# The first block of a fused recurrent layer: order of its mixed inputs, dense products and fillers

## What was changed

In step -1 the mixed inputs, the dense products and the fillers get another order and other buffers. Before: W and V mixed together, v and z, K and R mixed together, decay, k, G mixed, r, the next block's transposes, c02_0, g, h, c1v_0. Now: K and W together, R alone, k and z, decay, r with V's mix inside, G's mix, v, g with the next block's transposes inside, c02_0, h, c1v_0. The mixed input of R gets the tile `yT`, which is otherwise first used in step 1. The fillers are counted anew, in step 0 too (ahead of `mixWV`, `kv0` and `A0`). The weights are loaded in the order of use. Steps 0 to 17 keep their order.

```diff
+FIRST_TURNS = {"mixK": 0, "mixW": 1, "mixR": 2, "mixV": 3, "mixG": 4}
...
-BANK_FIRST = {"mixW": 0, "mixV": 1, "v": 1, "z": 0, "mixK": 0, "mixR": 1, "decay": 0, "k": 1, "mixG": 0, "r": 1, "xT": 0,
-              "c02_0": 1, "g": 0, "h": 1, "c1v_0": 1}
+BANK_FIRST = {"mixK": 1, "mixW": 0, "mixR": 1, "k": 0, "z": 1, "decay": 1, "r": 0, "mixV": 1, "mixG": 1, "v": 0, "g": 1,
+              "xT": 0, "c02_0": 0, "h": 1, "c1v_0": 0}
...
-PE_EDGE = {-1: ["mixWV", "v.0", "z", "v.1", "mixKR", "decay", "k.0", "k.1", "mixG", "r.0", "r.1", "xT", "c02_0", "g.0",
-                "g.1", "h", "c1v_0"],
+PE_EDGE = {-1: ["mixKW", "mixR", "k.0", "z", "k.1", "decay", "r.0", "mixV", "r.1", "mixG", "v.0", "v.1", "g.0", "xT",
+                "g.1", "c02_0", "h", "c1v_0"],
...
-DVE_EDGE = {-1: ["mixV", "mixW", "mixK", "mixR", "ln1_stats", "ln1", "mixG", "chain0", "chain0b", "xT", "c02_0",
-                 "c1v_0", "g"],
+DVE_EDGE = {-1: ["mixK", "mixW", "mixR", "ln1_stats", "ln1", "mixV", "chain0", "mixG", "chain0b", "xT", "g",
+                 "c02_0", "c1v_0"],
...
-IDLE = {(-2, "xT"): 14, (-2, "h"): 27, (-1, "mixWV"): 3, (-1, "v.0"): 14, (-1, "mixKR"): 4, (-1, "decay"): 6,
-        (-1, "k.0"): 4, (-1, "c02_0"): 10, (-1, "c1v_0"): 2, (0, "mixWV"): 2, (0, "kv0"): 2, (0, "A0"): 12}
+IDLE = {(-2, "xT"): 14, (-2, "h"): 27, (-1, "mixKW"): 3, (-1, "mixR"): 14, (-1, "k.0"): 8, (-1, "decay"): 3,
+        (-1, "c02_0"): 4, (-1, "h"): 6, (0, "mixWV"): 3, (0, "A0"): 4}
...
+        def mixed(name, blk):
+
+            if blk.off == 0:
+                return {"mixK": x5[1], "mixW": x5[0], "mixR": yT, "mixV": x5[1], "mixG": x5[0]}[name]
+            return x5[MIXES[name][2]]
...
-                            for m in (WK, WG, WR, WV, WO, FWK, FWR, FWV):
+                            for m in (WK, WR, WV, WG, WO, FWK, FWR, FWV):
```

More of the change, by code:

```diff
@@ L41 @@
          "mixG": (MG, 2, 0, 4)}
[L42 removed]
+JOINT = {"mixWV": ("mixW", "mixV"), "mixKR": ("mixK", "mixR"), "mixKW": ("mixK", "mixW"), "mixR": ("mixR",),
+         "mixV": ("mixV",)}
+FIRST_TURNS = {"mixK": 0, "mixW": 1, "mixR": 2, "mixV": 3, "mixG": 4}
 WR, WK, WV, WG, WO, FWK, FWR, FWV = range(8)
[L45 removed]
+DENSE = {"k": (WK, "mixK"), "g": (WG, "mixG"), "r": (WR, "mixR"), "v": (WV, "mixV")}
 BANK = {"mixW": 0, "mixV": 1, "wv": 1, "c02_1": 0, "z": 1, "c1v_1": 1, "v": 0, "mixK": 0, "mixR": 1, "decay": 0,
@@ L88 @@
            LAST + 1: ["wv.0", "wo@1", "wv.1", "wv@0", "x2T@1", "kk@1", "rr@1", "wv@1"]}
-ACT_EDGE = {-1: ["z", "v", "decay", "k", "r", "xT", "g", "h", "vtm0"],
+ACT_EDGE = {-1: ["z", "k", "decay", "r", "v", "xT", "g", "h", "vtm0"],
             LAST: ["kt0", "dec0", "att1", "E0", "gn_square", "gn_std", "E1", "vtm1", "E2", "yT", "E3", "kt1", "dec1",
@@ L101 @@
             LAST + 1: ["wo@1", "ln2_stats@1", "ln2@1", "wv", "x2T@1", "wv@0", "wv@1"]}
-POOL_EDGE = {-1: ["mixV", "mixW", "mixK", "mixR", "ln1_stats", "mixG", "rch0", "rch0b", "c02_0", "bon0"],
+POOL_EDGE = {-1: ["mixK", "mixW", "mixR", "ln1_stats", "mixV", "rch0", "mixG", "rch0b", "c02_0", "bon0"],
              0: ["mixV", "mixW", "rch1", "c02_1", "bon1", "rch1b", "mixK", "mixR", "ln1_stats", "mixG", "rch0",
@@ L271, in build, with turn_no @@
             freed[f"c1v_{b}"] = [(m1_ready, 2, b + 1), (vtm_ready, 2, b + 1)]
-        for name, (_, _, _, turn_) in MIXES.items():
-            freed[name] = [(mix_ready, 5, turn_ + 1)]
+        def turn_no(name, blk):
+            return FIRST_TURNS[name] if blk.off == 0 else MIXES[name][3]
+        def mixed(name, blk):
+            if blk.off == 0:
+                return {"mixK": x5[1], "mixW": x5[0], "mixR": yT, "mixV": x5[1], "mixG": x5[0]}[name]
+            return x5[MIXES[name][2]]
         def ran(name, step):
@@ L303, in readers_before @@
                 if which == turns[n][2]:
-                    return [(semaphore, at_.plus(AHEAD[name_] + step_ - step).count(per, more))
-                            for semaphore, per, more in freed[name_]]
+                    blk = at_.plus(AHEAD[name_] + step_ - step)
+                    if name_ in MIXES:
+                        return [(mix_ready, blk.count(5, turn_no(name_, blk) + 1))]
+                    return [(semaphore, blk.count(per, more)) for semaphore, per, more in freed[name_]]
             return []
@@ L472, in stage @@
                 elif name in MIXES:
-                    _, _, q, turn_ = MIXES[name]
-                    gp.wait_ge(mix_ready, a.count(5, turn_ + 1))
-                    t = x5[q][:, :, :].rearrange("p g (b t) -> p (g b) t", b=NB)
+                    gp.wait_ge(mix_ready, a.count(5, turn_no(name, a) + 1))
+                    t = mixed(name, a)[:, :, :].rearrange("p g (b t) -> p (g b) t", b=NB)
                     gp.tensor_tensor(t, t, xnT[:, :, :, 1:L1].rearrange("p g b t -> p (g b) t"),
@@ L695, in stage @@
                 elif name in MIXES:
-                    vec, _, q, _ = MIXES[name]
+                    vec = MIXES[name][0]
                     ve.wait_ge(done[name], a.count(1, 1))
@@ L699, in stage @@
                         last = ve.scalar_tensor_tensor(
-                            seqs(x5[q], g), ps[:, :, g * L:(g + 1) * L],
+                            seqs(mixed(name, a), g), ps[:, :, g * L:(g + 1) * L],
                             vecs[:, vec, g:g + 1], seqs(sx, g), ALU.add, ALU.mult)
@@ L1161, in joint_mix @@
                         pe.wait_ge(semaphore, value)
-                if i == -1 and names[0] == "mixW":
+                if i == -1 and names[0] == "mixK":
                     pe.wait_ge(lora_in, 16 * 8)
@@ L1217, in stage @@
                 elif name in DENSE:
-                    m, q, turn_ = DENSE[name]
+                    m, mix = DENSE[name]
                     if i == -1 and part == 0:
                         pe.wait_ge(wts_in[m], 16)
-                    pe.wait_ge(x5_ready, a.count(5, turn_ + 1))
-                    last = columns(ps, m, x5[q], part)
+                    pe.wait_ge(x5_ready, a.count(5, turn_no(mix, a) + 1))
+                    last = columns(ps, m, mixed(mix, a), part)
                 elif name in ("c02_0", "c02_1"):
```

## The computation

```python
xn = layernorm(x);  sx = token_shift(xn) - xn
xxx = tanh((xn + sx*maa_x) @ maa_w1)            # five low-rank pieces
x5 = xn + sx*(maa_stack + xxx @ maa_w2)         # mixed inputs K, W, V, R, G
w = exp(-exp(time_decay + tanh(x5[W] @ decay_w1) @ decay_w2))
r, k, v = x5[R] @ Wr.T, x5[K] @ Wk.T, x5[V] @ Wv.T
g = silu(x5[G] @ Wg.T)
# per head of 16 channels, over the tokens t:
a = k_t v_t^T;  out_t = r_t (u*a + s);  s = a + w_t*s
x = x + (groupnorm(out) * g) @ Wo.T
# then a second layernorm, token shift, and a gated feed-forward part
```

## The kernel as it stood

| | |
|---|---|
| median of three runs | 1585.89 us |
| the profiled execution's own time | 1586.14 us |
| its span in the trace | 1584.4 us |
| PE busy | 1539.5 us (97%) |
| DVE, POOL, ACT busy | 898.9, 589.7, 521.9 us |
| mean granted clock of PE | 0.995 of full speed |

### One profiled run, no edit

One profiled execution on the slowest core, in us unless ns is written; L12 is line 12 of the kernel. 1 busy time (PEld: TensorE's weight loads), 2 busy tenths in 40 slices (PEclk: granted clock), 3 DMA queues, 4 the chain that ended last, 5 costly groups with the idle time before them and its releaser, 6 DMA issues. The chain is left out here.

```text
span 1584.4 us, 45857 instructions
## 1 busy us (share of the span) xinstructions
PE 1539.5 (97%) x19880; PEld 1142.8 (72%) x19880; DVE 898.9 (57%) x1990; ACT 521.9 (33%) x910; POOL 589.7 (37%) x512
## 2 busy tenths in 40 slices
PE   7899899999999999999999999999999999999888
PEld 7777776768677677777768777676867767776554
DVE  2565656465574655666466575646657465555542
ACT  1233422334242333423324342333424333332331
POOL 2343525335252432525244262533525144252311
PEclk9999999999999999999999999999999999999999
DMA  7011102011020210202011010201102011010200
GB/s 288 4 45 41 46 6 65 25 36 52 10 70 15 62 28 27 60 4 73 18 39 51 26 56 11 65 25 35 52 6 72 16 55 35 20 53 6 74 9 27
DMA packets 56425, 67.73 MB, mean 43 GB/s; under 512 B 23264, under 2 KB 40032, under 8 KB 55200
## 3 DMA queue, kind: packets, MB, share of 16 engines
q1 hardware_dynamic: 56224, 64.79, 13.2%
HBM read 43.75 MB, written 8.39 MB: 33 GB/s over the span
## 5 line engine op out<-in xcount | busy, mean ns | idle before, releaser
L1137 PE MATMUL pair<-x,wts 128*128 128x256 f32 x2048 | 470.5, 383 | 0.9 <-POOL x L476 0.8
L1137 PEld LDWEIGHTS pair<-x,wts 128*128 128x128 f32 x2048 | 379.2, 190 | 59.1 <-issue 6.9
L476 POOL TENSOR_TENSOR x<-x,xnT 128x1024 f32<-128x1024 f32 x80 | 173.4, 2177 | 245.6 <-DVE x L699 235.3
L699 DVE SCALAR_TENSOR_TENSOR x<-pair,vecs,sx 128x256 f32<-128x256 f32 x320 | 131.0, 476 | 224.6 <-PE pair L1169 151.9
L894 ACT ACTIVATE at<-at_ps 128x512 f32<-128x512 f32 x128 | 76.4, 597 | 358.1 <-PE at_ps L1071 320.2
L1145 PE MATMUL pair<-wts,yT 128*128 128x512 f32 x240 | 112.6, 613 | 0.0
L1071 PE MATMUL at_ps<-rm,kc 128*16 128x128 f32 (+1 forms) x2048 | 110.0, 274 | 0.9 <-issue 0.9
L1145 PE MATMUL pair<-wts,cen 128*128 128x512 f32 x240 | 110.8, 604 | 0.0
L1137 PE MATMUL pair<-yT,wts 128*128 128x256 f32 x480 | 110.1, 382 | 0.0
L1145 PE MATMUL pair<-wts,sx 128*128 128x512 f32 x240 | 109.0, 598 | 0.7 <-ACT cen L880 0.7
L433 POOL TENSOR_TENSOR rT<-rT,t 128x256 f32<-128x256 f32 x32 | 23.8, 744 | 219.2 <-DVE p L593 219.2
(11 more groups left out here) (194 smaller groups left out, 2567.5 us busy)
## 6 DMA issues: line engine op xcount, KB each, us to landing
rm<-rst SPq DMA_DIRECT2D x1024, 12.0 KB, 1.8
xu<-in_x SPq DMA_DIRECT2D x16, 512.0 KB, 4.0
wts<-in_wts SPq DMA_DIRECT2D x8, 1024.0 KB, 14.1
kvs<-in_s SPq DMA_DIRECT2D x32, 256.0 KB, 2.9
s<-in_s SPq DMA_DIRECT2D x32, 256.0 KB
x<-in_x SPq DMA_DIRECT2D x15, 512.0 KB, 4.4
out<-sx SPq DMA_DIRECT2D x15, 512.0 KB, 3.0
prev<-in_prev SPq DMA_DIRECT2D x32, 4.0 KB, 3.9
```

The lines of the kernel that those rows point to most:

```text
L476: gp.tensor_tensor(t, t, xnT[:, :, :, 1:L1].rearrange("p g b t -> p (g b) t"), ALU.add).then_inc(x5_ready, 1)
L699: last = ve.scalar_tensor_tensor(seqs(x5[q], g), ps[:, :, g * L:(g + 1) * L], vecs[:, vec, g:g + 1], seqs(sx, g), ALU.add, ALU.mult)
L1137: last = pe.matmul(ps[:, g // 2, TB * (g % 2):TB * (g % 2 + 1)], wts[:, m, k, g * P:(g + 1) * P], source[:, k, :], start=(k == 0), stop=(k ...
```

## Expected

PE bounds the kernel, with 5.98 us idle in the first stretch. Waits 6.0 + fillers 1.0 + clock 1.45 - mix 1.1, rounded to 7.4; 1586.14 - 7.4 + 1.7 (clock at c02_1) = 1580.4, as median 1580.2; range 1577.8 to 1583.0.

## On the chip

| | before | changed |
|---|---|---|
| median of seven runs | 1585.96 us | 1580.86 us |
| lowest to highest | 1585.55 to 1586.97 | 1579.98 to 1581.57 |
| profiled execution | 1586.14 us | 1580.59 us |
| its span | 1584.4 us | 1578.8 us |

The account below looks back on a forecast made before the run.

Parts of the forecast that it names:

- Waits: First joint mix to step 0's joint mix: of PE's 5.98 us idle some 5.6 go; with hand-overs 6.0.
- The stretch: From the first joint mix's end to step 0's joint mix, which was to come 7.35 us earlier, rounded to 7.4.
- hand-overs: At the first block's waits: a tenth of a us for each of six, for overlap lost when a matmul waits.
- Fillers: First joint mix to step 0's joint mix: 38 filler matmuls instead of 42, 0.24 us each, give 1.0 us.
- the three waits for DVE: First block: three of four long PE waits name DVE, because r is the third product, so c02_0 and h come late.
- DVE in time: Ahead of h: chain ends near 62.8, gT is there at 68.8, PE reaches h at 70.5; 1.7 us to spare.
- 1.9 us of cover: DVE's 1.9 us between chain's end and transposes hides POOL's addition of G, at most 1.9 to 2.2 us; no cost taken.
- rival (b): Ahead of h: POOL holds the chain's late half beyond the cover, so h waits for DVE; 1582.2 us, chance 0.14.
- Step 0: c02_1 comes 11.1 us behind the mix, at 87.0; PE's idle becomes 4.1 us and the lower clock costs 1.7.
- Rival (a): At c02_1 of step 0 the clock does not fall, the 4.1 us wait being cut into pieces; 1578.5 us, chance 0.14.
- the rest as before: Behind step 0's low clock: steps 1 and later keep their work and their waits, and only move earlier.
- h's 1.45 us: h of the second block, with no wait ahead of it, runs at full clock and costs 1.45 us less.

Follow-up runs that it names:

- experiments 2: Kernel before, in its own order, with 20 fillers fewer in the first block: 1586.13 us against 1586.50, ratio 0.9999.
- experiment 3: Changed kernel with 19 fillers fewer, 18 in the first block and one ahead of step 0's mix: 1576.09 us, ratio 0.9933.
- Experiment 10: Changed kernel with R and V exchanged in the first block, r third again, and G's mix ahead of the chain: 1585.66 us, ratio 0.9997.
- experiment 1: Changed kernel with fillers in step 0's waits, five ahead of A1 and nine ahead of c02_1: 1578.72 us, ratio 0.9952.
- experiment 11: Changed kernel run again with no edit, on another chip: 1579.83 us against 1586.49 before, ratio 0.9958.
- Experiment 7: Kernel before with fillers at c02_1 of step 0 (three) and step 1 (eleven) and at the end (14): 1583.65 us, ratio 0.9984.
- experiment 5: Kernel before with only the change's fillers of step 0 (3, 0, 4 instead of 2, 2, 12): 1589.11 us, ratio 1.0015.
- experiment 9: Changed kernel with experiment 3's fillers, plus 3 ahead of A1, 12 and 11 at c02_1 of steps 0 and 1, 14 at the end: 1573.63 us, ratio 0.9918.

## Afterwards

### Why the prediction was right, and where it was off

Waits. Right in kind. 5.98 us of idle became 0.18; g waits 0.16 for POOL, where 0.3 had been put down, and v starts at 50.58, just behind ACT's exit of r (49.51 + 1.02). The added mix cost the 1.1 put down for it, and h gained 1.55 (2.65 + 1.92 against 1.95 + 1.07) where 1.45 had been put down. The stretch was to shrink by 7.35 us and shrank by 8.2; what is missing stands in the fillers. Counted from the start of each group to the next operation, without the wait between, the 42 fillers took 11.15 us before, 0.27 each, and the 38 take 8.96 now, 0.24 each. That is 2.2 us less, where 1.0 had been put down for their number and 0.4 for hand-overs (the prediction's six tenths on 5.6 would make 6.2, not the 6.0 of its sum); the dense products together take 0.2 longer. So the term that failed is that of the hand-overs, the overlap that a matmul loses when the next one waits: before, the groups of fillers stood ahead of operations that waited. That it is only hand-overs is inferred from these sums, not measured by itself.

Fillers. That four fewer count at all needed experiments 2 and 3: they do because PE became the path.

The cause. Experiment 10 shows that r's turn carries 5.35 of the 8.2 us, and without it the gain in time is gone, as the prediction's reading of the three waits for DVE said.

DVE in time. It was: gT ends at 68.7 and h starts at 69.7, so 1.0 us is left of the 1.7 predicted. POOL's addition did hold L622, which took 2.39 us here and 0.98 in the same kernel's chain of the second sequence, so 1.4 us were lost behind the 1.9 us of cover. The chain ended at 63.7, where 62.8 had been put down. The rule of the Trainium skill that GpSimd contends with Vector instructions that have two SBUF inputs (GPSIMD Engine Reference, section "8. Key points") fits that row; the cover made it free, and rival (b) did not come.

Step 0. c02_1 follows the mix by 11.00 us (11.1 predicted). The ten missing fillers are those behind the mix, four against fourteen; the list in the prediction also names the ones ahead of it. PE's idle there is 3.95 us (4.1), but not in one piece: 1.39 us ahead of A1, for the mask copies of DMA, and 2.46 ahead of c02_1. The prediction did not see the first of the two. The copies moved with PE only in part: they are issued once h is done (from 81.10 on before, from 74.04 on now, on SP), and PE came to A1 sooner behind h than before. The wait is hidden, since c02_1 waits for DVE anyway. The clock fell all the same. It cost 1.8 us (8.3 earlier at c02_1, 6.5 behind z), against 1.7 predicted, but the agreement is partly luck: 3.4 us of low clock behind the wait had been put down, and it was 6.8 us, of which 3.1 lay ahead of c02_1, where PE mostly waited. Rival (a) is refuted by experiments 1 and 11.

The rest. From step 0 on the distance to the kernel before was to stay, and it does: 6.4 us at c02_0 of step 0, and 6.5 to 6.6 from c02_0 of step 1 to the last c02_1. At the end the changed kernel's clock was low for longer, and 1.34 us were lost in the profiled execution. The prediction has no such term; this is the step that failed by its own words, "the rest as before". It also read only two cases of a wait with the clock low behind it, where the kernel before has this third one, 3.57 us ahead of L1290. Sum of the profiled execution: 0.3 (start) + 8.2 + 0.1 - 1.8 - 1.3 = 5.5, of 5.55 measured. In experiment 11 the same product took 5.25 us, less than before the change, so this loss belongs to the execution, not to the change.

Two errors, then, of opposite sign, 0.8 us too little in the first block and 1.3 too much at the end. That the sum for the profiled execution, 1580.4, came out 0.2 us from its 1580.59 is luck; that PE's waits went and h kept the full clock is not. h's 1.45 us, finally, were taken for certain from one profile. Experiment 7, which is the kernel before up to there, shows that they are not: it did not have that fall, and against such executions the change should win less.

### What to carry to other kernels

In a start-up stretch with one engine at work, order its products by the length of what hangs behind each on other engines: the product that feeds the longest chain goes as early as its inputs allow, and those with short exits go behind it as cover. Fillers in a wait that another engine ends cost nothing, and on the engine that is the path they cost their length until another engine becomes the path (3.7 of 4.6 us in experiment 3), so count them anew after every change of order. Ahead of a wait that PE cannot avoid, do the opposite, and fill it: by fillers alone experiment 5 lost 3 us, and experiment 1 won 1.8 us at the place, of which the next unfilled wait took a part back. Fillers that outlast the wait cost as well: the 11 of experiment 9 made c02_1 of step 1 late by 2.7 us.

### What the runs showed of the hardware that was not expected

A wait of the same length may or may not be followed by the lower clock: 2.33 us ahead of h in the kernel before were, 2.32 us at the same place in experiment 7 were not. The stretches at the lower clock read here lasted from 3.4 us (c02_1 in step 1 of the kernel before) to 6.8 us (around c02_1 of the changed kernel). The runs of one kernel spread by 0.8 to 3.6 us, and the clock goes with it: of the 63 runs of the kernel before beside the experiments, the 8 with a mean granted clock of 0.991 took 1587.39 to 1588.31 us and the 12 with 0.995 took 1585.33 to 1586.27. Which wait made the difference is not shown. And a term taken from a fall in one profile is the size of the loss, not its average.
